# A graph layer's gather: one tile in 64 fetched row by row from SyncE

## The chip, the cores and the metric

The kernel runs on one core of a Trainium2 chip. The metric is the device time of one execution in microseconds (us); three runs of the kernel before took 3883.0, 3883.38 and 3886.62 us, median 3883.38.

## What is computed

The layer normalises 12,500 node rows of 256 numbers, adds a graph convolution and a linear-attention mix, normalises again and adds a mixture-of-experts block. The graph convolution is the part that matters here:

```python
HW = H @ W                                   # H: the normalised rows
msgs = edge_vals[:, None] * HW[col]          # 200,000 edges
AHW = jax.ops.segment_sum(msgs, row, num_segments=N_NODES)
...
x = x + _L0_gnn_ref(xn, edge_index, edge_weight, ...) + _L0_mix_ref(xn[None], ...)[0]
x = x + _L0_ffn_ref(_layernorm(x)[None], ...)[0]
```

`HW[col]` is a gather of one row of 1 KB for each edge, and the sum over the edges of a node is a segment sum.

## The kernel before

A first stage sorts the edges by destination, writes `H @ W` to `h_table` in HBM, and ends about 715 us into the span. Then comes the gather stage, up to about 2850 us, and the expert stage follows it.

In the gather stage the edges stand in tiles of 128; a tile belongs to one block of 128 destination nodes. There are 1660 tiles. Four tiles make a set (415 sets), four sets make a turn (turns 0 to 103), and each set goes through three engines:

- GpSimd (POOL) gathers each tile with one indirect DMA (L721): 128 rows of `h_table`, at the row numbers that stand in a column of `records`, into `message`, a ring of four sets. Before set k it waits on `s_agg` until TensorE has used set k-4 (L727).
- VectorE (DVE) builds a selection matrix for each tile (`select`, L1776), adds the results of the set before to `acc` in SBUF (L1783), and reads the four block addresses for that from `tile_row` into registers (L1798, by the helper at L47 and L48). The same helper serves the expert stage, where VectorE loads five numbers of `xtile_row` at a time, except for a first load of four.
- TensorE (PE) multiplies `select` with `message` (L1213) once both are there, and then counts up `s_agg`.

Beside the sets, every turn carries a piece of the attention mix. Turns 2 to 50 are context turns: TensorE projects a pair of blocks (L1252) and sums up a context (L1266). Turn 51 turns the context into a weight. Turns 52 to 100 are mix turns: a projection (L1327), ScalarE's exponentials, a denominator (L1338), VectorE's reciprocal (L1949) and product (L1951), then TensorE's mix matmuls (L1347, L1349), whose result VectorE adds to `acc` (L1932). Turns 101 to 103 hold only sets.

SyncE (SP) issues what the mix reads. One turn's input `xt_in` (L522) goes into one of two buffers, and SyncE issues it when TensorE has read the input of two turns before; in mix turns the residual `x_in` follows (L536), after a wait for an earlier mix result. SyncE does no more in this stage, and its instructions run strictly in the order in which they are written.

The order on each engine is written out by hand; nothing is rescheduled.

Of the kernel before, what the change touches and what calls it, by code (L numbers as in the profile page):

```python
# [50 lines left out]
def gps_layer(nc, x, src, dst, edge_weight, gnn_W, gnn_b, mix_Wq, mix_Wkv, mix_Wproj, mix_bproj,  # L51
# [4 lines left out]
    F32, BF16, I32 = mybir.dt.float32, mybir.dt.bfloat16, mybir.dt.int32  # L56
    ALU, ACT, AX = mybir.AluOpType, mybir.ActivationFunctionType, mybir.AxisListType.X
    ds = bass.ds
    Offset = bass.IndirectOffsetOnAxis

    P = 128
    N, C = x.shape
    E = src.shape[0]
    KC = C // P
    NB = -(-N // P)
# [3 lines left out]
    EXPERTS, _, HID = ffn_W1.shape  # L69
# [23 lines left out]
    SET, SETS, RING = 4, 4, 8  # L93
# [5 lines left out]
    TSETS = TT // SET  # L99
# [5 lines left out]
    XG = 8  # L105
    XGROUPS = -(-NB // XG)
    assert MIX_TURN + 1 + PAIRS < TURNS_G and 2 * PAIRS == NB and MIX_TURN % 2 and RING == 2 * SETS

    TURN = 7
    TB = 2 * TURN  # L110
# [25 lines left out]
    with ExitStack() as whole:  # L136
        def sem(name):
            return whole.enter_context(nc.semaphore(name))

        def sb(name, shape, dtype, scope=whole):  # L140
            return scope.enter_context(nc.sbuf_tensor(name, shape, dtype))
# [94 lines left out]
        message = sb("message", [P, SETS, SET, C], F32, early)  # L236
        lane = sb("lane", [P, 1], F32, early)
        select = sb("select", [P, 2, SET, P], F32, early)
        inputs = ExitStack()
        read_back = sb("read_back", [P, 2, G8, P * PIECES], BF16, inputs)  # L240
        joined = sb("joined", [P, 2, P, PIECES], BF16, inputs)
# [129 lines left out]
        s_mix = sem("s_mix")  # L371
        s_mix_added = sem("s_mix_added")
        s_message = [sem(f"s_message{i}") for i in range(SETS)]
        s_acc_made = sem("s_acc_made")
        s_select = sem("s_select")
        s_agg = sem("s_agg")
# [40 lines left out]
        block = whole.enter_context(nc.Block())  # L417
        LISTED = [64 * len(range(i, K, 4)) for i in range(4)]
        PARTS = [(0, 1), (1, 5), (5, 9), (9, RSEG)]

        def part_of(k):
            return 1 + sum(b * P <= k * SET for a, b in PARTS)
# [26 lines left out]
        def _(sp):  # L449
# [93 lines left out]
            def stage_context(i, half):  # L543
                stage_turn(half, s_v_psum, i * 2 + (half - 3), i * 2 + (half - 3))

            def stage_mix(i, half):
                stage_turn(half, s_q_psum, i * 2 + (half - MIX_TURN - 2), i * 2 + (half - MIX_TURN - 1))
                bring_x(i, half)
            for i in range(2, MIX_TURN // 2):
                for half in range(2):  # L550
                    stage_context(i, half)
            stage_context(MIX_TURN // 2, 0)
            B1 = MIX_TURN // 2 + 1
            for half in range(2):
                stage_turn(half, s_v_psum, PAIRS, half)
                bring_x(B1, half)
            for i in range(B1 + 1, MIX_LAST):
                for half in range(2):
                    stage_mix(i, half)
            stage_mix(MIX_LAST, 0)  # L560


            sp.wait_ge(s_added, TSETS)
# [66 lines left out]
        def _(pool):  # L630
# [86 lines left out]

            def gather_set(k):
                pass_gate()
                for j in range(SET):  # L720
                    pool.indirect_dma_start(  # L721
                        out=message[:, k % SETS, j, :], out_offset=None, in_=h_table,
                        in_offset=Offset(ap=records[:, k * SET + j, 0:1], axis=0)).then_inc(s_message[k % SETS], 16)
# [336 lines left out]
        def _(pe):  # L1060
# [141 lines left out]

            def aggregate(k, slot, first=False):
                pe.wait_ge(s_select, k + 1)
                if first:
                    pe.wait_ge(s_message[slot % SETS], slot // SETS * 64 + 64)
                else:
                    pe.wait_ge(s_message[slot % SETS], (k - slot % SETS) * 16 + 64)
                if not (first and slot < 2):
                    pe.wait_ge(s_added, k - 1)  # L1210
                for j in range(SET):
                    ps = bank[(slot % 2) * 2 + j // 2][:, (j % 2) * C:(j % 2 + 1) * C]
                    last = nc.tensor.matmul(ps, select[:, slot % 2, j, :], message[:, slot % SETS, j, :], start=True, stop=True)  # L1213
                last.then_inc(s_agg, 1)

            def turn_weights():
# [25 lines left out]
            for k in range(AHEAD_SETS, RING):  # L1242
                aggregate(k, k, True)
            pe.wait_ge(s_back_out, RSEG)


            pe.wait_ge(s_late, 2)
# [252 lines left out]
        def _(dve):  # L1500
# [302 lines left out]

            for nth, (a, b) in enumerate(PARTS):
                dve.wait_ge(s_back_out, b)
                if nth:
                    dve.wait_ge(s_records, nth)
                part = slice(a * P, b * P)
                w1_i, w2_i, fa, fb = found[:, part, 0], found[:, part, 1], found_a[:, 0:(b - a) * P], found_b[:, 0:(b - a) * P]
                steps.done(V.tensor_single_scalar(records[:, part, 0], w1_i, (1 << 14) - 1, ALU.bitwise_and))  # L1810
                steps.done(V.tensor_scalar(fa, w1_i, 19, P - 1, ALU.logical_shift_right, ALU.bitwise_and))
                steps.done(V.tensor_scalar(fb, w1_i, 16, 7, ALU.logical_shift_right, ALU.bitwise_and))
                steps.settle()
                steps.done(V.tensor_copy(records[:, part, 1].bitcast(F32), fa))
                steps.settle()
                steps.done(V.tensor_scalar(fa, w2_i, (1 << 13) - 1, 3, ALU.bitwise_and, ALU.logical_shift_left))
                steps.settle()
                steps.done(V.tensor_tensor(fb, fb, fa, ALU.bitwise_or))
                steps.settle()
                steps.done(V.tensor_scalar(fa, w2_i, 16, 16, ALU.logical_shift_right, ALU.logical_shift_left))  # L1820
                steps.settle()
                steps.done(V.tensor_tensor(records[:, part, 2], fb, fa, ALU.bitwise_or))
                steps.settle()

                steps.done(V.tensor_scalar(fa, records[:, part, 2].bitcast(F32), 0.0, lane[:, 0:1], ALU.is_equal, ALU.mult))
                steps.settle()
                V.tensor_tensor(records[:, part, 0], records[:, part, 0], fa, ALU.max).then_inc(s_records, 1)
                if nth == 0:
                    for i in range(-(-TC // 512)):
                        n = min(512, TC - 512 * i)  # L1830
                        dve.wait_ge(s_tile_psum, i + 1)
                        V.tensor_scalar(tile_row[:, 512 * i:512 * i + n], bank[i][0:1, 0:n], float(NB - 1), float(CR),
                                        ALU.min, ALU.mult).then_inc(s_tile_row, 1)
                    dve.wait_ge(s_tile_row, -(-TC // 512))
                    dve.wait_ge(s_late, 2)
                    set_turn(0, 0, 0, first=True)
                elif nth == 1:
                    dve.wait_ge(s_acc_made, NB // 7)
                    set_turn(1, 1, 0)
                elif nth == 2:  # L1840
                    for k in range(2, AHEAD_SETS):
                        set_turn(k, k, 0)
            for k in range(AHEAD_SETS, RING):
                set_turn(k, k, 0)

            def block_stats(first_block, j):
                steps.done(V.bn_stats(stats[:, j, :], acc[:, first_block + j, 0:C]))
# [399 lines left out]
```

## Time and profile before

| what | value |
|---|---|
| runs | 3883.0, 3883.38, 3886.62 us |
| the profiled execution: span | 3887.8 us |
| TensorE busy, whole span | 2887.5 us (74%) |
| VectorE busy | 2629.6 us (68%) |
| GpSimd busy | 2506.9 us (64%) |
| gather stage, first to last indirect DMA | 714.8 to 2840.8 us |
| context turns, 800 to 1760 us | 763 gathers |
| mix turns, 1820 to 2780 us | 753 gathers |

The span runs from the first to the last instruction of the profiled execution, the only time of it that is recorded; it is 4.4 us above the median of the three runs. Whole-span shares say little here, as three stages with different limits follow each other. The gather stage is to be read by itself, context turns apart from mix turns. The idle time that the profile calls "issue" is time in which the engine waited for nothing that the profile can name.

### The profile page before, as it was taken

The page shows a single profiled execution, that of the slowest core. Times are in us where ns is not written, and L with a number is a line of the kernel's source. Part 1 is how long each engine was busy: PE and PEld are TensorE (multiplying, and loading weights), DVE is VectorE, ACT ScalarE, POOL GpSimd, SP SyncE. Part 2 cuts the span into 40 slices and gives each one's busy share as a digit, 9 for nine tenths or more (in the row PEclk, how much of TensorE's full clock was granted, in tenths as well). Part 3 has the DMA queues.
Part 4 walks back from the last instruction along what each step waited for, and adds up shares of the span by engine and source line. Part 5 has one row for each costly group of instructions (what it writes and reads, how often), then busy time and mean ns, then how long its engine had stood idle before and what let it go on. Part 6 is the DMA issues. An engine that isn't in the chain of part 4 may idle for free. (4 is left out here: it accounts for less than half of the span.)

```text
span 3887.8 us, 52674 instructions
## 1 busy us (share of the span) xinstructions
PE 2887.5 (74%) x16406; PEld 2386.0 (61%) x16407; DVE 2629.6 (68%) x6334; ACT 638.8 (16%) x1335; POOL 2506.9 (64%) x2431
## 2 busy tenths in 40 slices
PE   5947766476666767677777777777755799999998
PEld 5846666255555555555555555555532688888887
DVE  8899998365555555556888888888875444454444
ACT  8222222300000000000000000000023122122221
POOL 0037777477777777777777777777727378744444
PEclk9997777789899898988898989988977899999999
DMA  5857775633444343434444444444373365544443
GB/s 178 274 165 217 230 226 159 200 116 118 118 118 118 116 118 118 118 115 129 126 130 131 127 128 130 130 127 128 117 257 97 79 117 120 116 79 72 74 72 55
DMA packets 348240, 521.28 MB, mean 134 GB/s; under 512 B 54264, under 2 KB 267772, under 8 KB 348028
## 3 DMA queue, kind: packets, MB, share of 16 engines
q0 software_dynamic: 130944, 275.64, 28.3%
q1 hardware_dynamic: 166547, 187.72, 15.9%
q10 hardware_dynamic: 50537, 55.32, 4.7%
q8 instruction: 105, 1.72, 0.2%
q14 instruction: 107, 0.88, 0.1%
HBM read 378.21 MB, written 140.28 MB: 133 GB/s over the span
## 5 line engine op out<-in xcount | busy, mean ns | idle before, releaser
L721 POOL DMA_INDIRECT message<-h_table,records x1660 | 1597.3, 962 | 542.9 <-issue 526.6
L1213 PE MATMUL bank<-message,select 128*128 128x256 f32 x3320 | 891.4, 417 | 348.1 <-issue 305.0
L1783 DVE TENSOR_TENSOR acc<-acc,bank 128x256 f32 x1660 | 697.9, 420 | 552.0 <-PE bank L1213 381.4
L1213 PEld LDWEIGHTS bank<-message,select 128*128 128x128 f32 x3320 | 658.7, 206 | 532.3 <-issue 370.4
L765 POOL DMA_INDIRECT out<-acc,row_of x224 | 351.0, 1567 | 359.7 <-DVE acc L2192 236.8
L682 POOL DMA_INDIRECT lists<-placed,dest_i x300 | 351.1, 1170 | 331.6 <-ACT placed L898 237.4
L1776 DVE TENSOR_SCALAR select<-iota_n,records 128x128 f32<-128x128 f32 x1660 | 464.8, 360 | 15.0 <-ACT acc L939 13.1
L1461 PE MATMUL bank<-w,acc 128*128 x1792 | 407.7, 381 | 10.0 <-DVE acc L2176 9.9
L1448 PE MATMUL bank<-fx_t,acc 128*128 128x256 f32 x1792 | 407.0, 380 | 1.6 <-ACT fx_t L1034 1.6
L1448 PEld LDWEIGHTS bank<-fx_t,acc 128*128 128x128 f32 x1792 | 341.6, 191 | 48.8 <-issue 2.1
L1461 PEld LDWEIGHTS bank<-w,acc 128*128 128x128 f32 x1792 | 333.0, 191 | 53.2 <-issue 12.1
L2188 DVE TENSOR_TENSOR acc<-bank,table 128x256 f32<-128x256 f32 x224 | 84.6, 419 | 339.7 <-PE bank L1461 184.2
L754 POOL DMA_INDIRECT x_sorted<-acc,token_pos x196 | 191.9, 979 | 128.9 <-DVE acc L1876 69.5
L1347 PE MATMUL bank<-x_in,ident 128*128 128x256 f32 x196 | 95.5, 584 | 230.2 <-DVE act_kq L1951 230.2
L2176 DVE TENSOR_SCALAR acc<-bank,table 128x256 f32<-128x256 f32 x448 | 190.5, 478 | 42.5 <-PE bank L1448 33.1
L1347 PEld LDWEIGHTS bank<-x_in,ident 128*128 128x128 f32 x196 | 50.0, 277 | 258.7 <-DVE act_kq L1951 249.9
L983 ACT ACTIVATE exp_kq<-bank 128x512 f32<-128x512 f32 x49 | 29.3, 597 | 972.3 <-PE bank L1327 972.3
L1252 PE MATMUL bank<-w_cat,xt_in 128*128 128x256 f32 x784 | 188.1, 383 | 0.0
L1034 ACT ACTIVATE fx_t<-bank 128x512 f32<-128x512 f32 x112 | 66.9, 597 | 644.9 <-PE bank L1435 644.9
L1252 PEld LDWEIGHTS bank<-w_cat,xt_in 128*128 128x128 f32 x784 | 153.1, 195 | 22.5
L1949 DVE RECIPROCAL relu_kq<-exp_kq 128x512 f32<-128x512 f32 x49 | 164.3, 3353 | 1.7
L1079 PE MATMUL bank<-half_mask,onehot 128*98 128x2 bf16 x1575 | 133.8, 222 | 41.2 <-DVE onehot L1567 41.1
(307 smaller groups left out, 3657.8 us busy)
## 6 DMA issues: line engine op xcount, KB each, us to landing
rows<-block_dram SPq DMA_DIRECT2D x75, 514.5 KB
acc<-x_sorted SPq DMA_DIRECT2D x112, 260.0 KB, 2.9
message<-h_table,records POOLq DMA_INDIRECT x1660, 2.8
xt_in<-xt_dram SPq DMA_DIRECT2D x98, 256.0 KB, 2.9
x_sorted<-blank_rows ACTq DMA_DIRECT2D x42, 390.0 KB
lists<-zeros_list SPq DMA_DIRECT2D x8, 1664.0 KB, 15.1
read_back<-lists SPq DMA_DIRECT2D x13, 1024.0 KB, 6.7
x_sorted<-blank_rows SPq DMA_DIRECT2D x2, 6370.0 KB
```

The lines of the kernel that those rows point to most:

```text
L682: pool.indirect_dma_start(out=lists, out_offset=Offset(ap=dest_i[:, c, i:i + 1], axis=0), in_=placed[:, c % 4, i * G8 * PIECES:(i + 1) * G ...
L721: pool.indirect_dma_start(out=message[:, k % SETS, j, :], out_offset=None, in_=h_table, in_offset=Offset(ap=records[:, k * SET + j, 0:1], ...
L754: pool.indirect_dma_start(out=x_sorted[half], out_offset=Offset(ap=token_pos[:, b, k:k + 1], axis=0), in_=acc[:, b, :], in_offset=None).th ...
L765: pool.indirect_dma_start(out=out, out_offset=Offset(ap=row_of[:, ring, j:j + 1], axis=0), in_=fy[:, slot, j, :], in_offset=None, compute_ ...
L1213: last = nc.tensor.matmul(ps, select[:, slot % 2, j, :], message[:, slot % SETS, j, :], start=True, stop=True)
L1252: last = nc.tensor.matmul(ps[:, u * C:(u + 1) * C], xt_in[:, half, k, u * P:(u + 1) * P], w_cat[:, k, cols:cols + C], start=(k == 0), stop ...
L1448: last = nc.tensor.matmul(bank[2 + 2 * slot + h // 2][:, h % 2 * 2 * P:(h % 2 + 1) * 2 * P], w1_now[:, slot, k * HID + h * P:k * HID + (h ...
L1461: last = nc.tensor.matmul(bank[6 + slot][:, j * C:(j + 1) * C], hid_t[:, slot, k, j * P:(j + 1) * P], w2_flat[:, ds(expert + k * C, C)], s ...
L1776: return V.tensor_scalar(select[:, k % 2, j, :], iota_n[:, :], records[:, k * SET + j, 1:2].bitcast(F32), records[:, k * SET + j, 2:3].bit ...
L1783: added = V.tensor_tensor(to, to, ps, ALU.add)
L1949: steps.done(V.reciprocal(relu_kq[:, :], exp_kq[:, :]))
L2176: last = V.tensor_scalar(hid_t[:, slot, h, :], bank[2 + 2 * slot + h // 2][:, h % 2 * 2 * P:(h % 2 + 1) * 2 * P], table_flat[:, ds(expert ...
```

## The change

In every fourth turn, from turn 7 to turn 99, the last tile of the turn's last set is no longer gathered by GpSimd. These are 24 of the 1660 tiles. SyncE brings the tile's 128 rows with 128 transfers of one row of 1 KB, each from a register address in `h_table`, into `fetched`, which has two buffers. The 128 transfers are cut into four parts of 32, one part in each of four turns; the part is issued behind that turn's `xt_in` and `x_in`. For every eight rows SyncE first loads eight row numbers from `fetch_row` in SBUF into registers. The issue of a tile ends about two turns before the turn that uses it. From the third tile on, SyncE first waits until the tile before last has been used.

To have the row numbers of a tile side by side in one partition, VectorE copies the 24 columns of `records` to `fetch_f`, TensorE transposes them, and VectorE copies the result to `fetch_row`; that stands near sets 5 to 8. TensorE waits for the set's three gathers and for 128 landed rows before it uses such a set, and its fourth matmul reads `fetched`.

```diff
+    SP_SPAN, SP_LEAD = 4, 7
+    SP_FETCHED = (TURNS_G - SP_LEAD - 1) // SP_SPAN + 1
+    SP_TILE = (SP_LEAD * SETS + 3) * SET + SET - 1
+    fetched_of = {SP_TILE // SET + i * SP_SPAN * SETS: (0, i) for i in range(SP_FETCHED)}
...
+        fetched = sb("fetched", [P, 1, 2, C], F32, early)
+        fetch_f = sb("fetch_f", [P, FETCHED], F32, early)
+        fetch_row = sb("fetch_row", [FETCHED, P], I32, early)
...
+        def fetch_rows(eng, registers, queue, i, first, end):
+            if i >= 2 and first == 0:
+                eng.wait_ge(s_agg, {place: k for k, place in fetched_of.items()}[queue, i - 2] + 1)
+            at = i
+            for a in range(first, end, 8):
+                n = min(8, end - a)
+                rows_at = load_offsets(eng, registers[0:n], fetch_row[at:at + 1, :], a, n, NB * P - 1)
+                for j in range(n):
+                    eng.dma_start(fetched[a + j:a + j + 1, queue, i % 2, :], h_table[ds(rows_at[j], 1), :]).then_inc(s_fetched[queue][i % 2], 16)
...
+            def fetch_turn(turn):
+                i, part = divmod(turn - 2, SP_SPAN)
+                if i < SP_FETCHED:
+                    fetch_rows(sp, row_registers, 0, i, P * part // SP_SPAN, P * (part + 1) // SP_SPAN)
+            sp.wait_ge(s_fetch_row, 1)
+            for turn in (2, 3):
+                fetch_turn(turn)
             for i in range(2, MIX_TURN // 2):
                 for half in range(2):
                     stage_context(i, half)
+                    fetch_turn(2 * i + half)
             stage_context(MIX_TURN // 2, 0)
+            fetch_turn(MIX_TURN - 1)
+            fetch_turn(MIX_TURN)
...
                 for half in range(2):
                     stage_mix(i, half)
+                    fetch_turn(2 * i + half)
...
             def gather_set(k):
                 pass_gate()
-                for j in range(SET):
+                for j in range(SET - (k in fetched_of)):
...
-                if first:
-                    pe.wait_ge(s_message[slot % SETS], slot // SETS * 64 + 64)
-                else:
-                    pe.wait_ge(s_message[slot % SETS], (k - slot % SETS) * 16 + 64)
+                pe.wait_ge(s_message[slot % SETS], 16 * gathered_of(k))
+                if k in fetched_of:
+                    queue, nth = fetched_of[k]
+                    pe.wait_ge(s_fetched[queue][nth % 2], 16 * P * (nth // 2 + 1))
...
+                    rows_of = fetched[:, queue, nth % 2, :] if k in fetched_of and j == SET - 1 else message[:, slot % SETS, j, :]
...
             pe.wait_ge(s_back_out, RSEG)
+            pe.wait_ge(s_fetch_f, 1)
+            nc.tensor.transpose(bank[6][0:FETCHED, 0:P], fetch_f[:, :], ident[:, :]).then_inc(s_fetch_psum, 1)
...
+            dve.wait_ge(s_records, len(PARTS))
+            steps.done(V.tensor_copy(fetch_f[:, 0:SP_FETCHED], records[:, SP_TILE:SP_TILE + (SP_FETCHED - 1) * SP_SPAN * SETS * SET + 1:SP_SPAN * SETS * SET, 0]))
+            steps.settle()
+            V.engine_nop().then_inc(s_fetch_f, 1)
             for k in range(AHEAD_SETS, RING):
                 set_turn(k, k, 0)
+            dve.wait_ge(s_fetch_psum, 1)
+            V.tensor_copy(fetch_row[:, :], bank[6][0:FETCHED, 0:P]).then_inc(s_fetch_row, 1)
```

SyncE's instructions at the start of the gather stage, before the change (line numbers of the kernel before):

```order
31 L522 DMA xt_in<-xt_dram 128x512 [waits s_records]
32 L522 DMA xt_in<-xt_dram 128x512
33 L522 DMA xt_in<-xt_dram 128x512 [waits s_v_psum] x48
34 L536 DMA x_in<-in_x 128x2x256
35 L522 DMA xt_in<-xt_dram 128x512 [waits s_v_psum]
36 L536 DMA x_in<-in_x 128x2x256
```

The same place after the change (line numbers of the changed kernel; L448 is the row transfer with its address arithmetic, L551 is `xt_in`):

```order
31 L551 DMA xt_in<-xt_dram 128x512 [waits s_records]
32 L551 DMA xt_in<-xt_dram 128x512
33 L47 TENSOR_LOAD fetch_row [waits s_fetch_row]
34 L48 ISA
35 L448 REGISTER_ALU
36 L448 DMA fetched<-h_table 1x256
37 L448 ISA
38 L448 DMA fetched<-h_table 1x256
...
176 L448 DMA fetched<-h_table 1x256
177 L551 DMA xt_in<-xt_dram 128x512 [waits s_v_psum]
178 L47 TENSOR_LOAD fetch_row
```

Between two `xt_in` there now stand four register loads and 32 row transfers, each with one instruction of address arithmetic before it; ahead of the third `xt_in` stand two such parts.

GpSimd's gathers around set 30, before (two rows are one set):

```order
255 L721 DMA message<-h_table,records 128x256 [waits s_records,s_agg]
256 L721 DMA message<-h_table,records 128x256 x3
257 L721 DMA message<-h_table,records 128x256 [waits s_records,s_agg]
258 L721 DMA message<-h_table,records 128x256 x3
259 L721 DMA message<-h_table,records 128x256 [waits s_records,s_agg]
260 L721 DMA message<-h_table,records 128x256 x3
```

and after, with set 31 at rows 259 and 260:

```order
257 L767 DMA message<-h_table,records 128x256 [waits s_records,s_agg]
258 L767 DMA message<-h_table,records 128x256 x3
259 L767 DMA message<-h_table,records 128x256 [waits s_records,s_agg]
260 L767 DMA message<-h_table,records 128x256 x2
261 L767 DMA message<-h_table,records 128x256 [waits s_records,s_agg]
```

Set 31 has three gathers in place of four; the waits on GpSimd are as they were.

TensorE at set 31 after the change, behind which the context matmuls of the turn stand (L1260 is the set's matmul, L1315 the context):

```order
1371 L1260 MATMUL bank<-message,select 128x256 [waits s_fetched0_0,s_added,s_message3,s_select]
1372 L1260 MATMUL bank<-message,select 128x256 x2
1373 L1260 MATMUL bank<-fetched,select 128x256
1374 L1315 MATMUL bank<-v_sb,act_kq 128x129 [waits s_v,s_k]
```

and before:

```order
1370 L1213 MATMUL bank<-message,select 128x256 [waits s_added,s_message3,s_select]
1371 L1213 MATMUL bank<-message,select 128x256 x3
1372 L1266 MATMUL bank<-v_sb,act_kq 128x129 [waits s_v,s_k]
```

The set has one more wait, for the fetched rows, and the same number of matmuls.

## Rows read from the trace of the kernel before

**Rows 1.** The page's first line.
```profile
span 3887.8 us, 52674 instructions
```

**Rows 2.** Two stretches: busy PE, PEld, DVE, ACT, POOL (x count), clock, DMA, GB/s.
```profile
800.00:1760.00 960.00, 665.95 (x2676) 537.33 (x2677) 546.84 (x1573) 80.25 (x143) 727.83 (x763) 0.90 0.40 117
1820.00:2780.00 960.00, 690.26 (x2623) 539.69 (x2622) 783.78 (x1736) 51.01 (x94) 729.73 (x753) 0.90 0.44 129
```

**Rows 3.** One line's instructions: the gather L721; ns min/median/max, starts; then its waits.
```profile
L721 POOL DMA_INDIRECT message<-h_table,records x1660: 944/947/1435, 714.8 to 2840.8; - x185
...
  PE bank L1213: 3.0, 10
```

**Rows 4.** Timeline in a context turn: start, us, engine, line; idle before.
```profile
1246.83 0.95 POOL L721 DMA_INDIRECT message<-h_table,records  x1 [0.30 <-issue]
...
1249.72 3.34 PE L1213 MATMUL bank<-message,select 128*128 128x256 f32 x8 [2.28 <-issue]
```

**Rows 5.** Waits, context turns (800 to 1760 us): us in total, times, longest.
```profile
PE bank L1213 <- issue: 282.0, 162, 3.5
```

**Rows 6.** Waits, mix turns (1820 to 2780 us).
```profile
PE bank L1347 <- DVE act_kq L1951: 222.1, 47, 5.1
DVE acc L1932 <- PE bank L1349: 80.3, 47, 2.6
...
POOL message L721 <- PE bank L1213: 1.8, 6, 0.3
```

**Rows 7.** One line's instructions: VectorE's product L1951, once in each mix turn.
```profile
L1951 DVE TENSOR_TENSOR act_kq<-act_kq,relu_kq x49: 691/692/766, 1813.3 to 2798.7; 128x512 f32<-128x512 f32 x49
```

**Rows 8.** Timeline at the end of the mix turns (sets 404, 408).
```profile
2803.86 1.89 PE L1213 MATMUL bank<-message,select 128*128 128x256 f32 x8
...
2806.86 0.95 POOL L721 DMA_INDIRECT message<-h_table,records  x1 [0.30 <-issue]
...
2808.11 1.00 POOL L721 DMA_INDIRECT message<-h_table,records  x1 [0.30 <-PE bank L1213]
```

**Rows 9.** Timeline at the end of the gather stage.
```profile
2840.76 0.95 POOL L721 DMA_INDIRECT message<-h_table,records  x1 [0.30 <-issue]
...
2847.38 2.08 DVE L1783 TENSOR_TENSOR acc<-acc,bank 128x256 f32 x4 [4.65 <-PE bank L1213]
```

**Rows 10.** Timeline near sets 5 to 9.
```profile
773.99 0.51 DVE L1814 CAST records<-found_a 128x512 f32<-128x512 int32 x1
...
783.78 0.95 POOL L721 DMA_INDIRECT message<-h_table,records  x1 [4.49 <-issue]
```

**Rows 11.** One line's instructions, SyncE: small loads L457 and L595, register-addressed loads L608.
```profile
L457 SPq DMA_DIRECT2D dst_i<-in_dst x1: 252/252/252, 8.9 to 8.9; - x1
...
L595 SPq DMA_DIRECT2D xtile_row<-xtile_dram x2: 606/636/666, 2930.3 to 3130.1; - x2
...
L608 SPq DMA_DIRECT2D acc<-x_sorted x112: 367/373/469, 3030.5 to 3837.1; - x112
L608 SPq FUSED_REGOPS  x92: 42/46/51, 3131.0 to 3836.9; - x92
```

**Rows 12.** Timeline of SyncE at the start of the span.
```profile
8.90 0.25 SPq L457 DMA_DIRECT2D dst_i<-in_dst  x1
9.20 0.39 SPq L459 DMA_DIRECT2D gnn_w<-in_L_gnn_W  x1
```

**Rows 13.** One line's instructions: the helper's register load L47 and register arithmetic L48.
```profile
L47 DVEq TENSOR_LOAD <-tile_row x415: 339/343/604, 751.0 to 2846.8; - x139
L47 DVEq TENSOR_LOAD <-xtile_row x28: 342/1189/1451, 2986.1 to 3843.3; - x28
...
L48 DVEq FUSED_REGOPS  x443: 120/120/207, 751.7 to 3844.5; - x148
```

**Rows 14.** Waits of SyncE's own queue.
```profile
SPq L522 <- PE bank L1252: 966.9, 48, 39.8
SPq L536 <- PE bank L1349: 774.0, 46, 22.0
```

More of the change, by code:

```diff
@@ L107, in gps_layer @@
     assert MIX_TURN + 1 + PAIRS < TURNS_G and 2 * PAIRS == NB and MIX_TURN % 2 and RING == 2 * SETS
+    SP_SPAN, SP_LEAD = 4, 7
+    SP_FETCHED = (TURNS_G - SP_LEAD - 1) // SP_SPAN + 1
+    SP_TILE = (SP_LEAD * SETS + 3) * SET + SET - 1
+    fetched_of = {SP_TILE // SET + i * SP_SPAN * SETS: (0, i) for i in range(SP_FETCHED)}
+    assert max(fetched_of) < TSETS
+    FETCHED = SP_FETCHED
     TURN = 7
@@ L373, in gps_layer @@
         s_message = [sem(f"s_message{i}") for i in range(SETS)]
+        s_fetch_f = sem("s_fetch_f")
+        s_fetch_psum = sem("s_fetch_psum")
+        s_fetch_row = sem("s_fetch_row")
+        s_fetched = [[sem(f"s_fetched{q}_{i}") for i in range(2)] for q in range(1)]
         s_acc_made = sem("s_acc_made")
@@ L419, in gps_layer, with gathered_of @@
         PARTS = [(0, 1), (1, 5), (5, 9), (9, RSEG)]
+        def gathered_of(k):
+            return sum(SET - (n in fetched_of) for n in range(k % SETS, k + 1, SETS))
+        def fetch_rows(eng, registers, queue, i, first, end):
[7 more added lines that the diff above has]
+                    eng.dma_start(fetched[a + j:a + j + 1, queue, i % 2, :], h_table[ds(rows_at[j], 1), :]).then_inc(s_fetched[queue][i % 2], 16)
         def part_of(k):
@@ L548, in stage_mix @@
                 bring_x(i, half)
+            row_registers = [sp.alloc_register(f"row_{i}") for i in range(8)]
+            def fetch_turn(turn):
[5 more added lines that the diff above has]
+                fetch_turn(turn)
             for i in range(2, MIX_TURN // 2):
@@ L556, in _ @@
                 bring_x(B1, half)
+                fetch_turn(2 * B1 + half)
             for i in range(B1 + 1, MIX_LAST):
@@ L559, in _ @@
                     stage_mix(i, half)
+                    fetch_turn(2 * i + half)
             stage_mix(MIX_LAST, 0)
+            for turn in range(2 * MIX_LAST, 2 + SP_SPAN * SP_FETCHED):
+                fetch_turn(turn)
             sp.wait_ge(s_added, TSETS)
@@ L1212, in aggregate @@
                     ps = bank[(slot % 2) * 2 + j // 2][:, (j % 2) * C:(j % 2 + 1) * C]
-                    last = nc.tensor.matmul(ps, select[:, slot % 2, j, :], message[:, slot % SETS, j, :], start=True, stop=True)
+                    rows_of = fetched[:, queue, nth % 2, :] if k in fetched_of and j == SET - 1 else message[:, slot % SETS, j, :]
+                    last = nc.tensor.matmul(ps, select[:, slot % 2, j, :], rows_of, start=True, stop=True)
                 last.then_inc(s_agg, 1)
```

## The prediction, made before the changed kernel ran

> **What bounds the kernel now.** I read the gather stage alone, since only it changes, and asked first which engine never waits. The gather's own line shows 1660 indirect DMAs from 714.8 to 2840.8 us, 0.947 us each at the median, and in all of them GpSimd stood waiting for TensorE only ten times, 3.0 us together [rows 3]. Between two of them lie 0.30 us that end by nothing but the issue itself [rows 4]. So one tile costs GpSimd 0.947 + 0.30 = 1.25 us, and it seems to set the pace throughout. But an engine that never waits is the bound only if others wait for it, so the second view is the waits, context and mix turns apart.
>
> In context turns they do. A set's last gather ends at 1246.83 + 0.95 = 1247.78 us and TensorE starts the set 1.94 us later, after 2.28 us of idleness [rows 4]; such waits sum to 282.0 us in 162 places [rows 5]. A turn takes 960 / 763 x 16 = 20.13 us [rows 2], and GpSimd bounds it.
>
> In mix turns they do not. The list of waits has no entry any more in which TensorE waits for gathered rows; it waits 222.1 us, 47 times, for VectorE's product L1951, and VectorE waits 80.3 us, 47 times, for TensorE's mix matmuls [rows 6]. These two close a loop of their own: product, mix matmuls, set 0, projection, set 1, then on VectorE the additions, the reciprocal, the next product. L1951 runs once per turn, 49 times from 1813.3 to 2798.7 us, so the loop takes 985.4 / 48 = 20.53 us [rows 7]. GpSimd's own pace there is 960 / 753 x 16 = 20.40 us [rows 2]. The two are almost equal, and the loop is the slower. At the end of the mix turns GpSimd has therefore used up nearly the whole ring: set 404 leaves TensorE at 2803.86 + 1.89 = 2805.75 us, and the gather of set 408, which needs that, starts at 2806.86, only 1.11 us later; the next gather is already put down to TensorE [rows 8]. Behind the mix turns GpSimd sets the pace again until the stage ends, with the last gather at 2840.76 and the last addition over at 2849.46 us [rows 9]. The 1038 us of the expert stage follow unchanged.
>
> **What is removed.** 24 gathers, 24 x 1.25 = 30 us of GpSimd's time. They lie in turns 7, 11, ... 99: twelve up to turn 51 and twelve in mix turns 55 to 99. The first twelve are on the path: nothing but GpSimd holds TensorE back in those turns, and TensorE and VectorE have slack (666 and 547 us busy of 960) [rows 2]. That is 12 x 1.25 = 15.0 us. The second twelve lower GpSimd's pace from 20.40 to 20.40 - 1.25 / 4 = 20.09 us per turn, below a loop of 20.53 that does not contain it. GpSimd will then run into its ring wait. What remains of these 15 us is how much earlier set 408 can start, between 0 and the 1.11 us of [rows 8]; part of that gap is the signal's way, so I take 0.5. With the loop gone faster than I think, the other end is the full 15.
>
> **What is added on VectorE and TensorE.** Before set 5 stands a copy of 24 columns with a wait for its own end. At that place GpSimd is waiting for set 5, 4.49 us before the gather at 783.78 [rows 10], so the copy delays the whole stage. The nearest row is a conversion of 512 columns, 0.51 us [rows 10]; for 24 columns with its wait I take 0.4, between 0.1 and 0.6. The transpose and the second copy stand at set 8, where GpSimd is about three sets ahead and does not wait again; the delay of about a microsecond is hidden by that lead, and would cost as much if it were not. The extra wait of the 24 sets is hidden by TensorE's idleness before them in context turns, and in mix turns by its wait of 222.1 / 47 = 4.7 us for L1951, which stands behind set 3 [rows 6].
>
> **What is added on SyncE.** This decides. Between two `xt_in` now stand 32 row transfers and four register loads; let F be their time. SyncE is almost wholly idle before (966.9 us in 48 waits, then 774.0 in 46 [rows 14]). If F fits into a turn, every wait of SyncE is merely shorter: a turn's `xt_in` is released nearly two turns before its use, and the rows are issued two turns ahead. If F does not fit, `xt_in` slips later in every turn and SyncE paces all three engines. After the change a context turn lasts 20.13 - 0.31 = 19.8 us, and `xt_in` itself takes some 0.3 to 0.4, so F may be 19.4; in mix turns, with `x_in`, 19.7.
>
> One row: the nearest issue is L457, one partition and one contiguous run, 0.252 us [rows 11], with 0.05 to the next instruction (8.90 + 0.25 to 9.20) [rows 12]; the address arithmetic takes 0.046 [rows 11], and with its gap 0.09. That is 0.39 us, and 32 rows take 12.5. A register address by itself adds nothing that I can see: L608, with one, takes 0.373 [rows 11], like static loads of its size. One load of eight numbers: VectorE loads four in 0.343 us, but five in 1.189 [rows 13]. The eight lie aligned like the four, so I take two such loads, 0.69, and 0.12 twice for L48 [rows 13] with 0.1 of gaps: 1.0 us, four times 4.1. F = 16.6 us, and it fits. Bounds: a load of eight at the price of four gives F = 15.2; eight at 1.189 / 5 = 0.238 each give 1.9 and F = 21.5; and with issues like L595's (one partition, two runs, 0.636 [rows 11]) F would be 29. At the start two parts stand ahead of the third `xt_in`, 33 us from about 790 us, against two turns of 40 until it is needed: it fits too.
>
> **Sum.** 15.0 + 0.5 - 0.4 = 15.1 us less. The profiled execution's span of 3887.8 us [rows 1] becomes 3872.7; the median of the runs, 3883.4, becomes 3868.3. A measurement of this kernel tells a change from none at about 0.2%, 7.8 us, so this is faster by twice that bound.
>
> **Rivals.** First, SyncE becomes the bound (slower). Mechanism: the register loads cost by the number and not by the load. The five-number row speaks for it, the four-number row and the alignment against it. From F = 19.4 on it decides. At F = 21.5 a context turn would take 21.9 and a mix turn 22.2 us, so 48 x 1.8 + 46 x 1.7 = 165 us more, less some 20 that the rings and the first turns absorb: about 4030 us. With L595's issue time, F = 29, it would be some 850 us. Chance 16 in 100, most of it at small excess. A page of the Trainium skill takes this side: "Runtime: NRT & Kernel Launch", section "Instruction fetch mechanics", puts register loads (from HBM, there) at about 0.2 us per register even in bulk. The trace disagrees for loads of four (0.086 us per number) and agrees for five (0.238). By the page the loads would be 1.6 us each, F an estimated 20.3, and the time about 3915.
>
> Second, the mix turns follow GpSimd after all, so that all 24 tiles pay: 30 us, 3853. For it: GpSimd's pace and the loop's differ by only 0.13 us, which could mean that they hold each other. Against it: TensorE waits for no rows there at all. Chance 8.
>
> Third, within 0.2%: SyncE's transfers slow GpSimd's own issue. Its mean is 0.954 us in context turns and 0.969 in mix turns (727.83 / 763 and 729.73 / 753 [rows 2]), so it does depend on what runs beside it; another 0.015 on some 800 gathers eats 12 of the 15 us, and the time is about 3880. Against it: the number of bytes and the rate of issue beside it are small. Chance 8. That the change does not do what it says I rule out: the gathers go from four to three in these sets and nothing is put in their place on GpSimd.
>
> **Numbers.** Forecast 68 in 100, with a range of its own of 3863 to 3873 us (the copy's bounds, up to 1.1 from the ring, and the 3 us between runs). The second rival lies at 3853 and the third at 3880. Taking both in gives 3851 to 3884 and leaves out the first rival, 16 in 100. Faster 0.76, same 0.08, slower 0.16.
>
> **What would show it.** SyncE: between two `xt_in` about 16.6 us of work and then a wait; an issue near 0.25 and a load near 0.7 us. Without any wait left before `xt_in`, the first rival holds. GpSimd: 1636 gathers at unchanged 1.25; in the mix turns its waits for TensorE rise from 1.8 to about 13 us. L1951 still 20.5 us apart, starting and ending about 15 us earlier. If instead its distance falls to 20.2, the second rival holds; a gather above 0.96 us in context turns shows the third. I am wrong if the first `fetched` sets find TensorE waiting for rows, or if L1951 spreads above 21 us.

## The result and the profile after

| kernel | median of the runs, us | span of a profiled execution, us |
|---|---|---|
| before | 3883.57 (3883.0 to 3886.62) | 3887.8 |
| after | 3869.26 (3867.29 to 3873.73) | 3867.3 |

The ratio is 0.9966 with an interval of 0.9955 to 0.9977: 14.3 us less, against 15.1 forecast, 3869.3 against 3868.3. In the two profiled executions the spans differ by 20.5 us, of which 17.6 lie in the gather stage. About 6 of the 20.5 us are not the change: a run's time lies about 2 us above its span (3869.48 us for the profiled execution after), so the profiled execution of the kernel before took about 3890 us, longer than each of its six runs. Single executions of one kernel differ by some microseconds in this stage (E2 below is an example), so that sizes of a few us are taken from medians and the traces are read for who waits for whom.

The page of the changed kernel first, its span and its list of DMA issues. The 3072 one-row transfers (24 x 128) stand there under SyncE.

```profile
span 3867.3 us, 62660 instructions
...
fetched<-h_table SPq DMA_DIRECT2D x3072, 1.0 KB
```

Next the gather's own line, L721 before and L767 now (the columns of [rows 3]). There are 24 gathers fewer at the same 0.946 us, and the last one starts 17.1 us earlier than in [rows 3].

```profile
L767 POOL DMA_INDIRECT message<-h_table,records x1636: 944/946/1549, 714.8 to 2823.7; - x182
...
  PE bank L1260: 4.0, 13
```

The two stretches, to be held against [rows 2]: first context turns, then mix turns. A gather takes 716.66 / 749 = 0.957 us in context turns (0.954 before) and 723.67 / 745 = 0.971 in mix turns (0.969 before).

```profile
800.00:1745.00 945.00, 657.12 (x2666) 531.04 (x2667) 546.63 (x1572) 79.14 (x141) 716.66 (x749) 0.90 0.40 120
1805.00:2765.00 960.00, 690.45 (x2627) 539.96 (x2626) 785.32 (x1739) 51.02 (x94) 723.67 (x745) 0.90 0.43 129
```

The waits in context turns (800 to 1745 us). As in [rows 5], TensorE still waits for GpSimd's rows, about as often per turn: GpSimd still bounds these turns, with less to do.

```profile
PE bank L1260 <- issue: 251.9, 150, 3.3
```

The waits in mix turns (1805 to 2765 us). The pattern is that of [rows 6]: TensorE waits for VectorE's product (L2006, before L1951) and VectorE for TensorE's mix matmuls; neither waits for GpSimd to speak of.

```profile
PE bank L1396 <- DVE act_kq L2006: 216.9, 47, 4.8
DVE acc L1987 <- PE bank L1398: 77.0, 46, 2.0
...
PE bank L1260 <- issue: 5.0, 6, 1.6
```

GpSimd's own waits in that stretch:

```profile
POOL message L767 <- issue: 234.8, 739, 1.7
POOL message L767 <- PE bank L1260: 1.8, 6, 0.3
```

The product's line, against [rows 7]. The first product is 12.2 us earlier, the last 16.9, and the mean distance is (2781.8 - 1801.1) / 48 = 20.43 us, before 20.53.

```profile
L2006 DVE TENSOR_TENSOR act_kq<-act_kq,relu_kq x49: 691/692/693, 1801.1 to 2781.8; 128x512 f32<-128x512 f32 x49
```

One place late in the mix turns, from the timeline. A gather, 0.95 us long, ends at 2747.19; the next, of another set, starts 1.67 us later, which is 0.80 us after TensorE's set ended at 2746.16 + 1.89 = 2748.05. GpSimd stands at its ring there, and the profile calls the wait "issue".

```profile
2746.16 1.89 PE L1260 MATMUL bank<-message,select 128*128 128x256 f32 x8
2746.24 0.95 POOL L767 DMA_INDIRECT message<-h_table,records  x1 [0.30 <-issue]
2748.85 0.94 POOL L767 DMA_INDIRECT message<-h_table,records  x1 [1.67 <-issue]
```

The end of the stage, against [rows 9]: the last addition is over at 2831.84 us, before at 2849.46.

```profile
2829.76 2.08 DVE L1832 TENSOR_TENSOR acc<-acc,bank 128x256 f32 x4 [4.15 <-PE bank L1260]
```

Now SyncE. The lines of the row transfers and of the register loads with their arithmetic (ns, minimum, median and maximum):

```profile
L448 SPq MOVE fetched<-h_table x3072: 29/29/38, 790.9 to 2702.7; - x192
L448 SPq DMA_DIRECT2D fetched<-h_table x3072: 224/228/319, 791.0 to 2702.8; - x192
L448 SPq FUSED_REGOPS  x2688: 37/37/47, 791.4 to 2702.7; - x192
```

```profile
L47 SPq TENSOR_LOAD <-fetch_row x384: 692/785/961, 789.8 to 2698.7; - x192
```

The timeline of SyncE over a context turn. From the end of one `xt_in` (1670.67) to the end of the last row (1688.42) the part takes 17.75 us. Then SyncE waits until 1690.38 for the next `xt_in`. Before the first row lie 1.15 us with the load; with four loads that is 4.6, and the rest is 13.15 us for 32 rows, 0.41 each.

```profile
1670.31 0.36 SPq L551 DMA_DIRECT2D xt_in<-xt_dram  x1
1671.82 16.60 SPq L448 DMA_DIRECT2D fetched<-h_table  x32
1690.38 0.36 SPq L551 DMA_DIRECT2D xt_in<-xt_dram  x1
```

The waits of SyncE's queue, against [rows 14]: in the mix turns 2.6 us are left per turn on average, 2.2 without the longest wait (L565), in the context turns 1.9 us in 32 turns (L551).

```profile
SPq L565 <- PE bank L1398: 117.4, 46, 16.6
...
SPq L551 <- PE bank L1301: 59.5, 32, 4.5
```

In the first 17 context turns there is no such wait. SyncE starts the fetch late and catches up; the line of `xt_in` in the stretch from 820 to 905 us has five starts, 72.0 / 4 = 18.0 us apart, while a turn of the others takes 19.9 (945 / 749 x 15.75).

```profile
L551 SPq DMA_DIRECT2D xt_in<-xt_dram x5: 362/363/367, 825.4 to 897.4; - x5
```

### The profile page after: what moved, and what is told of

Read it like the earlier page. It is cut to its first block and busy times, and to the rows that moved or that the text cites. A ratio compares the mean times of both kernels' runs of the same rounds, so it can differ in the third digit from the quotient of the medians.

```text
span 3867.3 us, 62660 instructions
## 1 busy us (share of the span) xinstructions
PE 2880.9 (74%) x16403; PEld 2381.2 (62%) x16408; DVE 2631.6 (68%) x6336; ACT 638.7 (17%) x1335; POOL 2487.2 (64%) x2407
## 3 DMA queue, kind: packets, MB, share of 16 engines
q1 hardware_dynamic: 172691, 190.88, 16.1%
## 5 line engine op out<-in xcount | busy, mean ns | idle before, releaser
L767 POOL DMA_INDIRECT message<-h_table,records x1636 | 1578.6, 965 | 544.6 <-issue 527.3
L1260 PE MATMUL bank<-message,select 128*128 128x256 f32 x3272 | 873.5, 415 | 344.0 <-issue 276.9
L1260 PEld LDWEIGHTS bank<-message,select 128*128 128x128 f32 x3272 | 645.0, 205 | 524.2 <-issue 342.5
L811 POOL DMA_INDIRECT out<-acc,row_of x224 | 350.7, 1566 | 357.6 <-DVE acc L2247 234.8
## 6 DMA issues: line engine op xcount, KB each, us to landing
lists<-zeros_list SPq DMA_DIRECT2D x8, 1664.0 KB, 15.1
```

The costliest lines, as they stand in the source:

```text
L767: pool.indirect_dma_start(out=message[:, k % SETS, j, :], out_offset=None, in_=h_table, in_offset=Offset(ap=records[:, k * SET + j, 0:1], ...
L811: pool.indirect_dma_start(out=out, out_offset=Offset(ap=row_of[:, ring, j:j + 1], axis=0), in_=fy[:, slot, j, :], in_offset=None, compute_ ...
L1260: last = nc.tensor.matmul(ps, select[:, slot % 2, j, :], rows_of, start=True, stop=True)
```

## The experiments

The median of the kernel before was 3884.41 us beside E1 to E4, 3885.2 beside E5 to E8 and 3883.66 beside E9 to E11; each ratio is against these, and an interval in us is the ratio's times that median. The edits are shortened; `...` stands for lines left out.

| | kernel | median, us | ratio (interval) |
|---|---|---|---|
| E1 | fetch for context turns alone | 3869.08 | 0.9962 (0.9948 to 0.9975) |
| E2 | fetch for mix turns alone | 3884.15 | 1.0 (0.9991 to 1.0009) |
| E3 | fetch added, no gather removed | 3887.55 | 1.0011 (1.0002 to 1.002) |
| E4 | gathers removed, no fetch | 3870.27 | 0.9964 (0.9952 to 0.9977) |
| E5 | before, product split in two | 3881.33 | 0.999 (0.9981 to 0.9999) |
| E6 | after, product split in two | 3848.33 | 0.9903 (0.9888 to 0.9919) |
| E7 | loads written twice (no effect on the program) | 3870.61 | 0.9959 (0.9946 to 0.9973) |
| E8 | before, with the row numbers brought over | 3887.19 | 1.0002 (0.9993 to 1.0011) |
| E9 | after, all loads twice | 4004.24 | 1.0304 (1.0288 to 1.032) |
| E10 | after, half of the loads twice | 3872.53 | 0.9962 (0.9948 to 0.9975) |
| E11 | E6 without the fetch | 3847.46 | 0.9903 (0.9887 to 0.9918) |

**E1 and E2: which tiles pay.** E1 fetches the first 12 tiles only, E2 the last 12.

```
-    SP_FETCHED = (TURNS_G - SP_LEAD - 1) // SP_SPAN + 1
+    SP_FETCHED = 12                        # E1
-    SP_SPAN, SP_LEAD = 4, 7
+    SP_SPAN, SP_LEAD = 4, 55               # E2
-                i, part = divmod(turn - 2, SP_SPAN)
-                if i < SP_FETCHED:
+                i, part = divmod(turn - 50, SP_SPAN)
+                if 0 <= i < SP_FETCHED:
```

> Only the first 12 tiles (turns 7 to 51) are fetched by SyncE; the 12 of the mix turns go back to GpSimd. Theory (GpSimd bounds the context turns, the loop of VectorE and TensorE the mix turns): all of the gain is kept, about 3869 us, with L1951's counterpart still about 20.4 to 20.5 us apart. Rival (all 24 tiles pay alike, 0.6 us each): half of the 14 us goes, about 3876 us.

> Only the last 12 tiles (turns 55 to 99, the mix turns) are fetched by SyncE. Theory: nothing of the gain is left but at most 1 us, about 3883 us, while GpSimd's lead grows until it waits for its ring. Rival (all 24 pay alike): about 3876 us.

E1 keeps the whole gain with half of the tiles, 15.3 us (9.7 to 20.2 by its interval), and E2 gains nothing with the other half, 0.3 us (within 3.5 to either side). The twelve tiles of the mix turns pay nothing that can be measured. The product's line in E1 and E2 shows the size of the scatter too: E2 computes the context turns as before, and its first product stands 3.9 us earlier than in [rows 7].

```profile
L2006 DVE TENSOR_TENSOR act_kq<-act_kq,relu_kq x49: 691/692/702, 1797.2 to 2782.2; 128x512 f32<-128x512 f32 x49
```

```profile
L2006 DVE TENSOR_TENSOR act_kq<-act_kq,relu_kq x49: 691/692/693, 1809.4 to 2792.8; 128x512 f32<-128x512 f32 x49
```

**E3 and E4: the two halves of the change apart.** In E3 SyncE fetches all 24 tiles and TensorE waits for them, but GpSimd gathers them too and its copy is used. In E4 the gathers are left out and nobody fetches; TensorE takes the rows of the tile before, so that the sums of 24 tiles are left out; the copies of the row numbers stay.

```
-  for j in range(SET - (k in fetched_of)):       # E3, GpSimd
+  for j in range(SET):
...
-  rows_of = fetched[...] if k in fetched_of and j == SET - 1 else message[...]
+  rows_of = message[:, slot % SETS, j, :]

-  pe.wait_ge(s_fetched[queue][nth % 2], ...)     # E4, TensorE; SyncE's fetch out
+  rows_of = message[:, slot % SETS, j - (k in fetched_of and j == SET - 1), :]
```

> SyncE fetches all 24 tiles and TensorE waits for them, but GpSimd gathers every tile as before and TensorE uses GpSimd's copy: what is added, without what is removed. Theory: the addition costs only the copy before set 5, 0 to 1 us: 3883 to 3885 us. Rival (SyncE's transfers slow GpSimd's issue, and eat part of what the removal gives): 3888 us or more, with gathers above 0.96 us in the context turns.

> GpSimd leaves out the 24 gathers and nobody fetches them; TensorE uses the rows of the tile before in their place, so the sums of these 24 tiles are left out. What is removed, without what is added on SyncE. Theory: as the change itself, about 3869 us, since SyncE's work is hidden. Rival (SyncE's transfers cost something): clearly below, 3862 us or less. A full 30 us (3853) would say that the mix turns pay too, and that SyncE took it back.

E4 is as fast as the changed kernel: SyncE's transfers and TensorE's waits for them add nothing that can be measured to what the removal brings, and the mix turns don't pay even where nobody fetches. E3 is 3.1 us slower than before, 0.8 to 7.8 by its interval, more than the 0 to 1 of the theory and just short of the third rival's 3888. That rival asked for a slower gather, and E3's is not: in context turns it takes 716.25 / 751 = 0.954 us, as before.

```profile
800.00:1745.00 945.00, 716.25 (x751) 0.91 0.40 120
```

**E8: the row numbers alone.** To find the 3 us: the kernel before with the copies and the transpose that bring the row numbers to one partition, and without the transfers.

```
-                if i < SP_FETCHED:
+                if i < 0:
...
-                for j in range(SET - (k in fetched_of)):
+                for j in range(SET):
...
```

> The kernel before with only the copies and the transpose that bring the row numbers of 24 tiles to one partition, and no fetch by SyncE; GpSimd gathers everything. Theory (these stand beside other work): within 1 us of the kernel before, 3883 to 3885. Rival (the 3 us that the kernel with both gathers was longer come from these copies): 3887 to 3888.

E8's 3887.19 us lie in the rival's range, but the kernel before took 3885.2 beside it. The medians differ by 2.0 us, and the ratio's interval goes from 2.7 us below to 4.3 above: it tells neither way. The trace of the changed kernel gives the first copy's price. The copy takes 0.18 us. The gather that waits until TensorE has used set 5 (it is the first of set 9) started after a wait of 4.49 us at 783.78 [rows 10]; now it waits 5.20.

```profile
778.84 0.18 DVE L1893 CAST fetch_f<-records 128x24 f32<-128x24 int32 x1
779.06 1.11 DVE L1825 TENSOR_SCALAR select<-iota_n,records 128x128 f32<-128x128 f32 x4
...
784.81 0.94 POOL L767 DMA_INDIRECT message<-h_table,records  x1 [5.20 <-issue]
```

That is 0.7 us on GpSimd's path in this trace. In E3's own trace the same wait is 4.80 us, only 0.3 longer than before:

```profile
780.85 0.94 POOL L767 DMA_INDIRECT message<-h_table,records  x1 [4.80 <-issue]
```

Of the eleven traces with the copy, seven have 4.77 to 4.80 us there and four (the changed kernel, E6, E8, E9) 5.20 to 5.23; before and E5, which lack it, have 4.49 and 4.51. So the copy costs 0.3 us or 0.7; what makes it the one or the other was not tried. The rest of E3's 3.1 us stays unexplained.

**E5 and E6: the loop of the mix turns taken away as the bound.** The reciprocal and the product are done for one half of the columns and then the other, and TensorE may start the first half's mix matmul after the first product. E5 does so in the kernel before, E6 in the changed one.

```
-  V.reciprocal(relu_kq, exp_kq); V.tensor_tensor(act_kq, act_kq, relu_kq, ALU.mult).then_inc(s_qn, 1)
+  for u in range(2):      # columns of half u
+      V.reciprocal(r, e); V.tensor_tensor(a, a, r, ALU.mult).then_inc(s_qn if u else s_qn_0, 1)
-  pe.wait_ge(s_qn, g + 1)
+  pe.wait_ge(s_qn_0, g + 1)
   for u in range(2):
+      if u: pe.wait_ge(s_qn, g + 1)
```

> The kernel before, with the reciprocal and the product of a mix turn done for the first half of the columns and then for the second, and TensorE let into the first half's mix matmul after the first product. Theory (in a mix turn the closed loop of VectorE and TensorE is the bound, 20.5 us, and GpSimd's own pace of about 20.4 lies just under it): the loop becomes shorter, GpSimd's pace takes over, and 48 turns times at most 0.13 us makes 6 us at the most: 3878 to 3884. Rival (the loop's period is set by something else than the wait for the product, for instance by VectorE's own work): no change or slower by the two extra instructions of a turn, 3884 to 3895.

> The changed kernel with the same split of the product. Theory: once the loop is no longer the bound, the 12 tiles that SyncE fetches for the mix turns pay too: 12 x 1.25 = 15 us more at the most, 3850 to 3858, and below the split without the fetch by 20 to 30 us. Rival (the mix tiles don't pay for another reason, such as VectorE's own time): within 3 us of the changed kernel, 3866 to 3875.

E5 gains 3.9 us (0.4 to 7.4 by its interval), no more than the theory's 6 us. Its waits in the mix turns (1805 to 2760 us) have changed sides: TensorE now waits for gathered rows, 164.9 us, and for the product only 51.8.

```profile
PE bank L1214 <- issue: 164.9, 97, 3.2
PE bank L1350 <- DVE act_kq L1956: 51.8, 54, 2.1
PE bank L1214 <- DMA message<-h_table,records: 38.8, 16, 3.1
```

The change of sides alone proves little, since E3 and E8 show it without the split (last section). That the loop became shorter is told by the products: the median distance of one turn's first product to the next is 20.39 us before, 20.23 in E5 and 20.06 in E6. It is also told by the time of E6, where a tile less for GpSimd pays wherever it is taken. E6 is 33.0 us below E5, 3 more than the theory's upper end and about the whole 24 x 1.25 = 30, and 22.3 below E7, which is the changed kernel again beside it. It comes out 1.7 below the range of the theory, which had left the 3.9 us of the split itself out of the sum. GpSimd's pace is not fixed either: a gather in the mix turns takes 717.69 / 747 = 0.961 us in E5 and 718.08 / 742 = 0.968 before (1805 to 2750 us); why was not tried. The last gather in E5 and in E6: 29.0 us apart.

```profile
L722 POOL DMA_INDIRECT message<-h_table,records x1660: 944/947/1453, 714.7 to 2835.7; - x185
```

```profile
L768 POOL DMA_INDIRECT message<-h_table,records x1636: 943/947/1475, 714.7 to 2806.7; - x182
```

E6 is the fastest kernel of the study, 36.9 us below before.

**E11: the fetch left out of E6.** In E6 GpSimd is the bound nearly everywhere, so a slower issue of its gathers would show in the time. The edit is that of E4, made in E6; the sums of 24 tiles are left out.

> The changed kernel with the split of the product, the 24 gathers left out and nobody fetching these rows (TensorE takes the tile's rows before it, so the sums of 24 tiles are left out). GpSimd is the bound in nearly all turns here, so that a slower issue of its gathers would show. Theory (SyncE's single-row transfers cost GpSimd and the ends nothing): 3845 to 3850, as with the fetch. Rival (the transfers cost some us in GpSimd's issue or in the copies): 3838 to 3845, below the same kernel with the fetch.

E11 and E6 differ by 0.9 us, where each interval leaves about 6 us to either side, so that the times alone can exclude no cost of a few us. The gathers of the two in the stretches 800 to 1740 and 1805 to 2750 us, first E6: 0.956 and 0.961 us each, then E11: 0.954 and 0.956.

```profile
800.00:1740.00 940.00, 712.89 (x746) 0.91 0.40 120
1805.00:2750.00 945.00, 717.59 (x747) 0.92 0.44 131
```

```profile
800.00:1740.00 940.00, 712.68 (x747) 0.91 0.40 118
1805.00:2750.00 945.00, 716.75 (x750) 0.92 0.44 130
```

With the fetch a gather is 0.005 us longer in the mix stretch and less in the other; the third rival needed 0.015. Between the changed kernel and E4 it is 0.957 against 0.956 us in context turns and 0.971 against 0.973 in mix turns. So no trace shows a slower issue of the size that the rival asked for.

**E7, E9 and E10: when SyncE decides.** E7 issued each load twice into the same registers.

```
+                eng.load(registers[0:n], fetch_row[at:at + 1, a:a + n])
```

> The changed kernel with each load of 8 row numbers into registers issued twice: 4 x 0.8 = 3.2 us more work of SyncE in a turn in which it fetches a quarter of the four tiles' rows. Theory (SyncE's work is free only as long as a turn's part, 17.6 us in the changed kernel, is shorter than a turn): the part becomes 20.8 us, longer than the 19.7 us that a context turn leaves and than the 20.1 that a mix turn leaves, and SyncE becomes the bound in all 96 turns: about 1.2 to 1.6 us each, 3950 to 4020. Rival (the two fetch buffers and the rings give SyncE room enough): 3867 to 3875.

It failed as an experiment: its trace has 384 loads of SyncE as before, so that the second load never became an instruction, and the run repeats the changed kernel. E9 loads into two sets of registers and uses every second one of each; E10 does so for the first two of a part's four loads.

```
-  rows_at = load_offsets(eng, registers[0:n], fetch_row[...], a, n, NB * P - 1)
+  sets = [load_offsets(eng, registers[8 * s:8 * s + n], fetch_row[...], a, n, NB * P - 1) for s in range(2)]
+  rows_at = [sets[j % 2][j] for j in range(n)]
```

> The changed kernel with each 8 row numbers loaded into two sets of registers, of which the transfers use every second one of each: 4 loads and their 4 additions more in a turn's part, about 4 x 0.96 = 3.8 us. Theory (SyncE's work is free only as long as a turn of it is shorter than the others'): SyncE, which took 18.0 us for a context turn wherever it was behind, takes 21.8 there and about 22.1 in a mix turn, against 19.9 and 20.4; 46 x 1.9 + 48 x 1.7 = 169 us, less up to 60 us of lead that it had at the end: 3970 to 4050. Rival (the rings and the two fetch buffers give SyncE room enough): 3867 to 3875.

> The same with the first two of the four loads of a turn's part issued twice, into two sets of registers: 1.9 us more of SyncE's work in a turn, 19.9 us in a context turn and 20.2 in a mix turn. Theory: just under the turns of the other engines (19.9 and 20.4), but SyncE starts the fetch 2.3 turns late and has no room left to catch up, so TensorE waits for the first fetched rows and the gain of the context turns goes wholly or in part: 3869 to 3890. Rival (the rings and the two fetch buffers give room enough): 3867 to 3873, with no wait of TensorE for fetched rows in the trace.

E9 is 120.6 us slower than before and 135 slower than the changed kernel. SyncE's timeline there, in a context turn: the part takes from 1426.60 to 1447.51, 20.9 us, and the next `xt_in` follows without a wait; the turn is 21.3 us long. The expectation had 21.8, since a second load of the same numbers costs less than the first (last section).

```profile
1426.24 0.36 SPq L552 DMA_DIRECT2D xt_in<-xt_dram  x1
1428.55 18.96 SPq L449 DMA_DIRECT2D fetched<-h_table  x32
1447.56 0.36 SPq L552 DMA_DIRECT2D xt_in<-xt_dram  x1
```

And TensorE's longest wait in context turns (800 to 1745 us) is for `xt_in`, not for the fetched rows:

```profile
PE bank L1302 <- DMA xt_in<-xt_dram: 267.0, 43, 7.5
```

That is 6.2 us each time. TensorE's granted clock is lower there, 0.82 against 0.90 in the changed kernel, but TensorE is the engine that waits in these turns.

With the product's starts 1870.3 to 2915.7 in E9 a mix turn takes 21.78 us, before the extra loads 20.43. So 46 x (21.3 - 19.9) + 48 x (21.78 - 20.43) = 129 us, near the 135 measured.

E10's part takes 19.4 us, from 1676.19 to 1695.63; `xt_in` follows at once there too, 19.84 us after the one before.

```profile
1675.83 0.36 SPq L553 DMA_DIRECT2D xt_in<-xt_dram  x1
1678.15 17.48 SPq L450 DMA_DIRECT2D fetched<-h_table  x32
1695.67 0.36 SPq L553 DMA_DIRECT2D xt_in<-xt_dram  x1
```

Yet it is as fast as the changed kernel within the scatter. Its 3872.53 us lie in the range of the theory and in that of the rival, so the trace has to decide. TensorE waits for `xt_in` a little and still mostly for GpSimd, and not for fetched rows, which the theory had expected; there the rival was right:

```profile
PE bank L1262 <- issue: 231.2, 142, 3.3
...
PE bank L1303 <- DMA xt_in<-xt_dram: 11.4, 7, 3.5
```

E10 stands just at the limit: SyncE has hardly a wait left and costs next to nothing.

## Why the prediction was right

**What bounds the kernel.** Right, and shown by E1, E2, E5 and E6: a tile less for GpSimd pays about 1.25 us in a context turn (15.3 / 12 in E1) and nothing that can be measured in a mix turn, until the loop of VectorE and TensorE is made shorter; then all 24 pay.

**The gain of 15.0 + 0.5.** The sum was right to 1 us. So close a match is in part luck, since the interval of the gain goes from 8.9 to 17.5 us. The medians of E1 and E2 bear out the split into the two terms. In the profiled executions it can be seen too, though not in the first and the last product alone. The starts of the single products show that the 4.7 us by which the mix turns are shorter are no faster loop: 3.7 of them lie in the first three distances, 63.7 us in all before and 59.9 after. At the fourth product the changed kernel stands 16.0 us earlier, at the last 16.9. E1, with no tile removed from the mix turns, is 16.1 us earlier at the first product and 16.5 at the last.

One reading was too fine: that the loop is 0.13 us slower than GpSimd. The 20.53 us are a mean with slow turns in it; the median distance is 20.39 us before and after, and also in E1, E2 and E8. A steady turn of the loop is thus as long as GpSimd's 20.40, and that the twelve tiles there pay nothing doesn't rest on a difference: to gain, both would have to become shorter.

**GpSimd runs into its ring.** Right, under another name and smaller. Its idle time in the mix stretch is 234.8 + 1.8 = 236.6 us for 745 gathers. In E8, where all tiles are gathered, no such wait is longer than 0.3 us; there it is 229.8 + 0.3 us for 755 gathers, 0.305 each.

```profile
POOL message L767 <- issue: 229.8, 754, 0.3
POOL message L767 <- PE bank L1257: 0.3, 1, 0.3
```

At that price 227.1 of the 236.6 us belong to the issue, and 9.5 are waits. The same sum gives 9.0 us in E2 and 8.6 in E4, and nothing in E1, whose mix turns keep all their gathers. The forecast was about 13, and put down to TensorE; the profile gives TensorE 1.8 and calls the rest "issue".

**The copy.** Right in size, 0.4 us forecast between 0.1 and 0.6: 0.3 us in seven traces, 0.7 in four, among them that of the changed kernel. The transpose and the second copy are hidden, as forecast: at 789.2 to 789.8 us GpSimd's gathers follow each other at 0.30 us.

**SyncE's work.** It fits, as forecast, but with less room: 17.75 us against 16.6. Two terms were short, the rows by 0.02 us each (a MOVE of 0.029 us per row was not counted, though L608 of the kernel before has one too, which [rows 11] leaves out) and the loads with what stands around them, 1.15 against 1.0. Two loads of four were a fair stand-in for one of eight, 0.69 against 0.785. The limit of 19.4 is borne out: a part of 19.4 us (E10) costs next to nothing, one of 20.9 (E9) costs 135 us.

**The first rival.** What it says of a part that is too long is so, as E9 shows, with `xt_in` late as it was told; the changed kernel lies 1.7 us of a turn below it. In the changed kernel's trace TensorE has no wait for fetched rows: the last transfer of the first tile is issued at 861.0 us, and TensorE uses the tile at 902.9. What the rival had wrong is the price. The row of the register loads, 0.785 us for eight, is 0.098 us per number, near the 0.086 of the loads of four and far from the 0.238 of the loads of five; so a price by the number is not refuted, only so high a one. The Trainium skill, "Runtime: NRT & Kernel Launch", section "Instruction fetch mechanics", has about 0.2 us per register (from HBM). This row, whose loads are from on-chip memory, shows half of that.

**The second rival** fell by E2 and E4, and its time of 3853 is about what E6 gives once its condition is met. **The third** fell by the gather's 0.957 us in context turns, by E4 and by E11.

## What to carry to other kernels

Work taken off an engine pays only in the turns in which others wait for that engine; so count the tiles by what bounds their turn, and where two paces lie within 1% of each other, shorten the other loop as well (here 14 us became 37). Work given to an idle queue is free only up to the length of a turn: price it by instruction, its small moves and register loads included, and compare the sum with what the shortest turn leaves, since beyond it each microsecond is paid in every turn.

## What the runs showed that was not expected

The mix turns have more than one way to run. In the profiled execution of E8, whose mix turns are those of the kernel before, TensorE waits for gathered rows as well, where [rows 6] has no such wait. E3 shows the same. The two rows of each (1805 to 2765 us), first E3, then E8:

```profile
PE bank L1260 <- issue: 152.0, 104, 3.0
PE bank L1396 <- DVE act_kq L2006: 99.8, 46, 3.2
```

```profile
PE bank L1257 <- issue: 150.6, 98, 3.1
PE bank L1393 <- DVE act_kq L2003: 122.8, 45, 3.5
```

Their products lie (2787.1 - 1809.6) / 48 = 20.36 and (2792.0 - 1813.4) / 48 = 20.39 us apart, against 20.53 in [rows 7], while the median distance is 20.39 in all three. So a loop that waits for VectorE and one that waits for GpSimd take the same time here: with the two paces so close, an execution can fall to either side, and the time hardly shows it. What makes it fall was not tried.

A second load of the same eight numbers right behind the first is cheaper. In E9, where the loads come in pairs, the first of a pair has a median of 0.791 us and the second 0.538, never above 0.566; where each load is issued once, the median is 0.785 and the minimum 0.692. Whether the same numbers or the short distance make it cheaper was not tried.
